# One transformer-style tower on one core: activation tables named in the program, a wait taken off the first norm, start-up transfers reordered

### What is the reference?

```
h = table[tokens] + bias
x = layernorm(h)                          # eps 1e-5
xx = shift_by_one(x) - x;  x_j = x + xx * mix_j      for j in k, r, v, w, a, g
r, k, v = x_r @ Wr, x_k @ Wk, x_v @ Wv
w = -softplus(-(w0 + tanh(x_w @ w1) @ w2)) - 0.5;  a = sigmoid(a0 + x_a @ a1 @ a2)
gate = sigmoid(x_g @ g1) @ g2;  v = v + (v - v) * sigmoid(v0 + x_v @ v1 @ v2)
kk = k * k_k / max(norm(k * k_k per head), 1e-12);  k = k * (1 + (a - 1) * k_a)
for t: S = S * exp(-exp(w_t)) + (S @ -kk_t) (kk_t a_t)^T + v_t k_t^T;  y_t = S r_t
y = groupnorm(y) * ln_w + ln_b + (r k r_k).sum() * v;   h = h + (y * gate) @ Wo
h = h + moe(layernorm(h))                 # top-1 of 8 experts, 256 -> 512 -> 256, gelu
```

### What was edited?

The program names the table sets itself, at three places: natural_log_exp_and_others once at the start, sigmoid_and_others at the head of P.v, natural_log_exp_and_others again behind P.lg's Sigmoid. F.xn no longer waits for res_ok. The constants come in one transfer, after the bias; k's weight and r's weight have semaphores of their own and come first, the other ten transfers share one, and the output weight goes last. DVE, ACT, POOL and PE wait for the constants and, where they use it, for the bias apart.

```diff
+        consts_at = at[0]
         for name, width in CONSTS:
             cst[name] = carve(width)
+        all_consts = arena[:, consts_at:at[0]]
...
-            at_c = 0
-            for name, width in CONSTS:
-                sp.dma_start(cst[name], consts[:, at_c:at_c + width]).then_inc(s["consts_in"], 16)
-                at_c += width
-            sp.dma_start(bias_rows, tok_bias[:, :]).then_inc(s["consts_in"], 16)
-            for n, key in enumerate("rkvo"):
-                sp.dma_start(w_sb[key], W[n]).then_inc(s["weights_in"], 16)
-            for dst, src in ((w1_sb, w1), (a1_sb, a1), (v1_sb, v1), (g1_sb, g1)):
+            sp.dma_start(bias_rows, tok_bias[:, :]).then_inc(s["bias_in"], 16)
+            sp.dma_start(all_consts, consts[:, :]).then_inc(s["consts_in"], 16)
+            sp.dma_start(w_sb["k"], W[1]).then_inc(s["wk_in"], 16)
+            sp.dma_start(w_sb["r"], W[0]).then_inc(s["wr_in"], 16)
+            sp.dma_start(w_sb["v"], W[2]).then_inc(s["weights_in"], 16)
+            for dst, src in ((v1_sb, v1), (w1_sb, w1), (a1_sb, a1), (g1_sb, g1)):
                 sp.dma_start(dst, src[:, :, :]).then_inc(s["weights_in"], 16)
...
+            sp.dma_start(w_sb["o"], W[3]).then_inc(s["weights_in"], 16)
...
             A = nc.scalar
+            A.preload_act_table_set("natural_log_exp_and_others")
             act.wait_ge(s["zeroed"], 2)
-            act.wait_ge(s["consts_in"], 16 * (len(CONSTS) + 1))
+            act.wait_ge(s["consts_in"], 16)
...
                 elif step == "F.xn":
-                    act.wait_ge(s["res_ok"], n)
                     act.wait_ge(s["lessm_ok"], n)
...
                 elif step == "P.v":
+                    A.preload_act_table_set("sigmoid_and_others")
                     act.wait_ge(s["v_ps"], n)
...
                     A.activation(low_g, ps[:, 0, 0:NT], ACT.Sigmoid)
+                    A.preload_act_table_set("natural_log_exp_and_others")
...
                 elif step == "P.k":
                     if i == 0:
-                        pe.wait_ge(s["weights_in"], 16 * 12)
+                        pe.wait_ge(s["wk_in"], 16)
...
                 elif step == "P.r":
+                    if i == 0:
+                        pe.wait_ge(s["wr_in"], 16)
...
                 elif step == "P.v":
+                    if i == 0:
+                        pe.wait_ge(s["weights_in"], 16 * 10)
```

More of the change, by code:

```diff
@@ L173, in build @@
         ps = ctx.enter_context(nc.psum_tensor("ps", [128, 8, 512], F32))
-        names = """route consts_in weights_in ids_in rows_in0 rows_in1 rows_in zeroed m_half w_half s_half biased res_ok stats1_ok
+        names = """route consts_in bias_in wk_in wr_in weights_in ids_in rows_in0 rows_in1 rows_in zeroed m_half w_half s_half biased res_ok stats1_ok
         mom1_ok sd1_ok rstd1_ok lessm_ok xn_ok xT_ps xT_carry xT_ok xx_ok mix_ok k_ps kk_ok sq_ok r_ps v_ps v_ok lv_ps lv_ok
@@ L277, in _ @@
                                         ).then_inc(s[f"rows_in{t // CH}" if t < 2 * CH else "rows_in"], 16)
-            pool.wait_ge(s["consts_in"], 16 * (len(CONSTS) + 1))
+            pool.wait_ge(s["consts_in"], 16)
+            pool.wait_ge(s["bias_in"], 16)
             def emit(step, i):
@@ L511, in _ @@
             dve.wait_ge(s["zeroed"], 1)
-            dve.wait_ge(s["consts_in"], 16 * (len(CONSTS) + 1))
+            dve.wait_ge(s["consts_in"], 16)
             V.tensor_scalar(less_k_a, head_of["k_a"], -1.0, 1.0, ALU.mult, ALU.add).then_inc(s["zeroed"], 1)
+            dve.wait_ge(s["bias_in"], 16)
             state_by = state.rearrange("p (b e) h i -> p e b (h i)", e=2)
@@ L796, in _ @@
         def _(pe):
-            pe.wait_ge(s["consts_in"], 16 * (len(CONSTS) + 1))
+            pe.wait_ge(s["consts_in"], 16)
             pe.wait_ge(s["zeroed"], 1)
```

### Where does the old version spend its time?

How to read it: one execution, slowest core, us unless ns; L and a number is a source line. 1 busy time by engine, 2 the same in 40 slices (tenths; PEclk the granted TensorE clock), 3 DMA queues, 4 the chain that set the end, 5 groups by cost and what they waited for, 6 DMA issues and landing times.

```text
span 605.3 us, 23440 instructions
## 1 busy us (share of the span) xinstructions
PE 478.3 (79%) x10547; PEld 352.0 (58%) x10548; DVE 288.4 (48%) x657; ACT 274.3 (45%) x467; POOL 157.1 (26%) x141
## 2 busy tenths in 40 slices
PE   0069999799799799799799897763938799999900
PEld 0046687587587587587587576552514376676600
DVE  3138695665565575665575554234264122222213
ACT  1276966935835936935833833021400233333300
POOL 6503423223223223313241331101017000000054
PEclk9996999879779889879779878775955599999965
DMA  7900000000000000000000000002952121211135
GB/s 191 319 0 2 4 4 4 3 3 5 3 4 3 3 4 3 4 3 4 4 3 4 3 3 5 4 3 80 402 231 104 52 62 61 66 64 61 44 112 174
DMA packets 20806, 31.97 MB, mean 53 GB/s; under 512 B 3952, under 2 KB 16362, under 8 KB 20586
## 3 DMA queue, kind: packets, MB, share of 16 engines
q1 hardware_dynamic: 18378, 24.25, 11.6%
q0 software_dynamic: 2336, 6.30, 3.4%
HBM read 20.32 MB, written 10.22 MB: 50 GB/s over the span
## 4 chain that ended last, share of the span: by engine, by line
PE 64%; ACT 15%; POOL 8%; DVE 7%; issue 4%; DMA 2%; POOLq 0%; DVEq 0%; ACTq 0%
PE ps L1194 7%; PE ps L1211 7%; PE ps L808 5%; PE ps L820 3%; PE ps L815 3%; PE ps L914 2%; POOL arena L275 2%; POOL sorted_x L322 2%; PE ps L982 2%; POOL arena L328 2%; PE ps L867 2%; PE ps L1202 2%; PE ps L875 2%; ACT L412 2%; ACT L410 2%
## 5 line engine op out<-in xcount | busy, mean ns | idle before, releaser
L1194 PE MATMUL ps<-arena 128*128 x92 | 46.2, 627 | 0.3 <-issue 0.3
L328 POOL DMA_INDIRECT arena<-sorted_o,arena x16 | 15.7, 978 | 112.4 <-DMA sorted_o<-arena 107.8
L838 PE MATMUL ps<-arena 128*128 128x128 f32 x32 | 6.9, 354 | 48.0 <-ACT arena L349 26.6
L1211 PE MATMUL ps<-arena 128*128 x184 | 43.6, 380 | 0.8 <-ACT arena L475 0.8
L521 DVE SCALAR_TENSOR_TENSOR arena<-arena 128x256 f32<-128x256 f32 x96 | 41.0, 477 | 4.6 <-PE ps L855 3.9
L766 DVE TENSOR_TENSOR arena<-ps,arena 128x512 f32<-128x512 f32 x23 | 15.9, 692 | 49.6 <-PE ps L1194 49.6
L808 PE MATMUL ps<-arena 128*128 128x256 f32 x128 | 34.6, 418 | 2.6 <-DVE arena L521 2.6
L1211 PEld LDWEIGHTS ps<-arena 128*128 128x128 f32 x184 | 33.2, 190 | 5.0 <-issue 1.5
L815 PE MATMUL ps<-arena 128*128 128x256 f32 x128 | 35.3, 423 | 1.0 <-ACT arena L445 0.8
L467 ACT COPY arena<-ps 128x256 f32<-128x256 f32 x23 | 8.6, 373 | 59.8 <-PE ps L1183 59.7
L838 PEld LDWEIGHTS ps<-arena 128*128 128x128 f32 x32 | 4.6, 179 | 50.6 <-issue 50.6
(11 more groups left out here) (270 smaller groups left out, 1213.7 us busy)
## 6 DMA issues: line engine op xcount, KB each, us to landing
arena<-W SPq DMA_DIRECT2D x16, 512.0 KB, 9.9
sorted_x<-arena SPq DMA_DIRECT2D x1, 2944.0 KB, 15.0
arena<-sorted_x SPq DMA_DIRECT2D x23, 128.0 KB, 2.0
sorted_o<-arena SPq DMA_DIRECT2D x23, 128.0 KB, 1.7
arena<-b SPq DMA_DIRECT2D x1, 2048.0 KB, 19.8
out<-arena SPq DMA_DIRECT2D x16, 128.0 KB, 2.5
arena<-W SPq DMA_DIRECT2D x4, 256.0 KB
arena<-consts SPq DMA_DIRECT2D x4, 64.0 KB, 2.0
```

The lines of the kernel that those rows point to most:

```text
L328: pool.indirect_dma_start(out=back[:, t, :], out_offset=None, in_=sorted_o[:, :], in_offset=bass.IndirectOffsetOnAxis(ap=place[:, t:t + 1] ...
L1194: last = mm(ps[:, 2 + b, :], x_sT[b][:, p, :], W1_sb[:, bass.ds(e * (2 * HID) + p * HID, HID)], start=p == 0, stop=p == 1)
L1211: last = mm(ps[:, 6 + b, 0:C], hT[b][:, m, :], W2_sb[:, bass.ds(e * (HC * C) + m * C, C)], start=m == 0, stop=m == HC - 1)
```

### How long did it take before?

| | |
|---|---|
| runs | 608.09, 607.51, 605.13 us; median 607.51 |
| profiled execution | span 605.3 us from first to last instruction; no other time of that execution is given |
| PE busy | 478.3 us, 79% of the span |
| DVE, ACT, POOL busy | 288.4, 274.3, 157.1 us |
| mean granted TensorE clock | 0.838 |

### What was expected?

PE was taken to bound the eight slabs, ScalarE counting only where PE waits for it. Terms summed to 64.6 us off the 605.3 span, 540.7, by the median 542.9; forecast 542, range 531 to 560 (its own 533 to 551).

### What happened to the run time?

Run time went down by 9.3%.

The changed kernel takes 552.47 us, median of four runs (548.98 to 559.37), against 607.8 of the kernel before on the same chip: ratio 0.9073, 95% interval 0.9033 to 0.9113. The ratio leaves out the run of 559.37, which lies over 1.5% above the fastest. The forecast was 542, its range 531 to 560. So the change is faster, as said, and gains some 10 us less than the sum. The narrower range that the prediction gave its own sum, 533 to 551, is missed by 1.5 us.

The account below looks back on a forecast made before the run.

Parts of the forecast that it names:

- The first norm: Start: F.xn, no longer waiting for POOL's residual sum, starts at 13.9 instead of 25.40 us, -11.5 (-10.9 to -14.5).
- the second gather, issued at 5.36, decides: Start: the second gather's landing, taken as 5.9 us, sets when the first statistics start, at 11.3.
- Slab 1: Start-up: three fewer loads net (3.85 us) ahead of F.xT, -3.7, at the least 0 if first gathers hide it.
- cap: Slab 1: PE's wait of 3.71 us at F.xT limits what the 3.85 us of removed loads can gain.
- What is late next?: Start: POOL's sums still end at 25.4 or a little later, but their first reader is O.add, three turns away.
- Waits and clock: Slab 2 wait -1.0, five F.xT waits -16.7, last turn's wait -2.5; full clock: five passes -23.7, last turn -4.0.
- DVE takes PE's wait over: Rival, F.xT to Q.T3: DVE 1 to 2.5 us late in six passes, 6 to 15 given back, 547 to 556; chance 0.12.
- Slower than before: Rival, passes from 74.89 to 355.38: never-resting PE granted mean clock below 0.78; at 0.70, 641 us; chance 0.02.
- Tail: Last slab's O.red: DVE's wait of 2.11 us shrinks as its loads go, -1.5.

Follow-up runs that it names:

- e12_numbers_first_weights_free: Changed kernel with the token numbers as SP's first transfer, weights not held for the first gathers: 547.65 us, ratio 0.9007.
- e6_numbers_first: Changed kernel with token numbers as SP's first transfer and weights held until the first two gathers landed: 547.04 us, ratio 0.8997.
- e1_tables_only: Kernel before with the three named table sets alone, start as before: 561.47 us, ratio 0.9263.
- e3_filled_wait: Kernel before, all loads kept, with seven unread matmuls ahead of F.xT in the five later turns: 588.35 us, ratio 0.972.
- e10_two_loads_back: Changed kernel with two more table loads at the head of P.v (36 loads): 583.64 us, ratio 0.9564.
- e7_changed_again: Changed kernel run once more, unaltered, on the chip of the run with numbers first and weights held: 554.25 us, ratio 0.9109.
- e5_old_transfers: Kernel before with the three named table sets and without F.xn's wait for res_ok, transfers as before: 550.05 us, ratio 0.9079.
- e4: Changed kernel with three more table loads at the head of P.v (44 loads): 605.8 us, ratio 0.9963.
- e11: Kernel before without F.xn's wait for res_ok and nothing else changed (67 loads, old transfers): 595.61 us, ratio 0.9814.
- e2_start_only: Changed kernel without the three named table-set lines (67 loads): 599.94 us, ratio 0.9886.

### Why was the prediction right, and where 10 us are missing?

**The first norm** (-11.5, bounds -10.9 to -14.5) came as -8.45, outside its bounds. The step that failed: "the second gather, issued at 5.36, decides" with a landing of 5.9. Both numbers were of the kernel before, where 15 transfers of constants kept SP busy and the DMA engines were half idle. Stretch 4 to 8 us, the kernel before and then the changed one (last columns clock, DMA share, GB/s):

```profile
4.00:8.00 4.00, 0.00 (x0) 0.00 (x0) 0.46 (x1) 0.00 (x0) 3.02 (x4) 1.00 0.53 112
```

```profile
4.00:8.00 4.00, 0.00 (x0) 0.00 (x0) 0.63 (x2) 0.00 (x0) 1.67 (x2) 1.00 1.04 364
```

Fewer issues let the constants and weights fill the DMA engines in just the microseconds in which token numbers and gathers are on the way. The prediction named the weights "in flight beside it" and still took the old landing time; that POOL's 8 KB of token numbers stand beside the same traffic it did not consider. e12_numbers_first_weights_free and e6_numbers_first show each part.

**Slab 1** (-3.7, at the least 0): -3.0. e1_tables_only has the loads alone: POOL's sums are waited for there and no mix is slowed, and from F.xn to F.xT it takes 16.91 us (25.51 to 42.42) instead of 20.51, 3.6 less, near the forecast. But the wait was no cap: 1.34 of it is left, and PE itself is ready 1.2 sooner (10.69 us after P.k's start instead of 11.93). The changed kernel takes 17.50, and of the 0.6 more, 0.50 is ACT's idle time for DVE's factor behind the slowed mixes. "What is late next?" was answered with POOL's sums' readers; that the sums move beside DVE's mixes was not seen. The Trainium skill, "SBUF — State Buffer", section "SBUF: two separate sides", says that VectorE and GpSimd share a pair of ports under an exclusive lock; the 3.29 beside POOL's 2.13 against 0.88 alone agree with it. The same sums fall on other work of DVE in other runs (in e12_numbers_first_weights_free on F.xn's factor itself, 1.53 instead of 0.15), so what they cost depends on when they run; no run removed them.

**Waits and clock** (-1.0, -16.7, -2.5, -23.7, -4.0: 47.9 in all): -46.8 measured over the same stretch. The five passes sum to 53.7, forecast 53.0; the last turn took 8.71, forecast 9.0; every F.xT behind slab 1 is without a wait. e1_tables_only and e3_filled_wait carry this from both sides: the loads away, the clock stays; the loads kept and only the idling filled, the clock stays too.

**DVE takes PE's wait over**: in two turns Q.T3 waits for L634 (the mask product, L630 before), 0.49 and 0.47. The mechanism is there, at well under the 1 us that the prediction set as its mark. By the time alone the result lies within this rival's 547 to 556; it is the trace, with 1.0 us of such waits in all instead of 6 to 15, that speaks against it.

**Slower than before**: out, with 1.00 granted from 50 to 304 us.

**Tail** (-1.5): +1.7. The wait itself went as worked out. Timeline of the changed kernel, the last slab's output norm:

```profile
349.95 0.68 DVE L650 TENSOR_REDUCE arena<-arena 128x8 f32<-128x512 f32 x1
350.66 0.30 ACT L444 ACTIVATE arena<-arena 128x8 f32<-128x8 f32 x1 [1.09 <-DVE arena L650]
350.99 0.21 ACT L446 ACTIVATE arena<-arena 128x8 f32<-128x8 f32 x1
351.24 0.69 DVE L653 SCALAR_TENSOR_TENSOR arena<-ps,arena 128x512 f32<-128x512 f32 x1 [0.61 <-ACT arena L446]
```

0.61 instead of 2.11. What came on top is the clock, and e10_two_loads_back shows the term without it; the same stretch there:

```profile
332.84:383.53 50.69, 40.39 (x1641) 32.74 (x1640) 20.56 (x38) 8.49 (x21) 8.55 (x7) 0.81 0.02 4
```

At the clock of before, 0.81, the stretch is 50.69 instead of 52.66, so 2.0 shorter; from there to the changed kernel's 54.16 it is 3.47, and PE's busy time differs by 3.48 (43.87 less 40.39). The prediction took the tail's clock as given and let its phase vary at the start only. Of the other runs without long waits ahead of it, six had 0.71 to 0.77 in this stretch (the changed kernel again, e7_changed_again, 0.76 and 52.25) and e5_old_transfers 0.82 with 50.86; of those with long waits (before, e4, e10, e11) four had 0.81 or 0.82, and e2_start_only 0.75; e3_filled_wait, with only the last turn's wait left, had 0.77. Why the clock is lower there more often behind a stretch at full speed is not settled.

The missing 8.0 on the span (548.7 against 540.7): 3.0 first norm, 0.7 slab 1, 1.1 waits and clock, 3.2 tail. The median lies 2.0 above the profiled execution's 550.48, which is itself 1.8 above its span; the prediction added 2.2 for that step.

So the range was met although two terms came out beyond what was allowed for them: the first norm outside its bounds, the tail with the other sign. The two that carry the gain, the waits and the clock behind them, came within 1.1 us of 47.9.

### What carries over to other kernels?

Look for PE's few-microsecond waits first: here the wait was 3.3 us and the slow clock behind it cost 4 to 5 more, and naming the table sets in the program took both away (67 loads to 20, some 46 us). When transfers at the start are merged or reordered, follow the smallest one that something waits for, here 8 KB of token numbers, and give it the first place: made as it was, the reordering gained nothing that could be measured, and with the numbers first F.xn came 4.5 us earlier. A landing time read from a trace holds for the traffic of that trace.

### What did the runs show of the hardware that was not expected?

Beside the two outcomes of waits of one length (four slow passes of six, behind 2.0 us as behind 3.3): single turns can lose the clock without any long wait. A stretch of e12_numbers_first_weights_free, right behind Q.T3, in a turn whose F.xT had no wait (Q.T3 itself waited 0.48 for DVE; the 0.49 and 0.47 of the changed kernel brought no such fall):

```profile
143.90:154.00 10.10, 10.10 (x211) 8.20 (x212) 7.14 (x17) 1.82 (x5) 2.22 (x3) 0.61 0.01 3
```

PE is busy throughout, at a clock of 0.61, and that turn takes 41.9 us (F.xT at 133.47 and 175.40) where the next takes 37.2. e5_old_transfers had one such turn too (41.1), and so had e7_changed_again (42.6), the changed kernel itself, whose first profiled execution had none. At some 4 to 5 us each they are of the size of the spread between single runs (549 to 559 for the changed kernel); what sets them off stays open.
